# Delta rule, attention and feed-forward: order of VectorE's and ScalarE's work, and one table set for log and exp

**Profile.** How to read it: one execution, slowest core, us unless ns; L and a number is a source line. 1 busy time by engine, 2 the same in 40 slices (tenths; PEclk the granted TensorE clock), 3 DMA queues, 4 the chain that set the end, 5 groups by cost and what they waited for, 6 DMA issues and landing times. The chain is left out here.

```text
span 5682.7 us, 81944 instructions
## 1 busy us (share of the span) xinstructions
PE 4824.2 (85%) x24459; PEld 3104.9 (55%) x24459; DVE 3843.3 (68%) x6409; ACT 2875.2 (51%) x5207; POOL 2330.1 (41%) x3008
## 2 busy tenths in 40 slices
PE   6899758999568999989999899999999786888767
PEld 4566535555336666666666666666666443444433
DVE  5777673222357777777777777777777386888767
ACT  5666361111035655555556555555555325777633
POOL 3466410110225545545555454554545145444300
PEclk8999878999778999999999999999999898999989
DMA  2111005244431111121111211111111023222200
GB/s 65 31 31 31 15 30 210 91 138 158 142 105 52 45 47 43 44 61 52 45 43 51 59 48 46 41 49 50 48 46 40 14 77 88 54 55 54 92 13 26
DMA packets 360251, 345.35 MB, mean 61 GB/s; under 512 B 125313, under 2 KB 257921, under 8 KB 358625
## 3 DMA queue, kind: packets, MB, share of 16 engines
q1 hardware_dynamic: 315200, 269.94, 16.0%
q0 software_dynamic: 44704, 71.14, 4.0%
HBM read 264.76 MB, written 75.89 MB: 60 GB/s over the span
## 5 line engine op out<-in xcount | busy, mean ns | idle before, releaser
L1939 POOL TENSOR_TENSOR delta_rule_suffix<-delta_rule_suffix,delta_rule_prefix 128x256 f32<-128x256 f32 x448 | 498.3, 1112 | 1080.6 <-ACT delta_rule_prefix L2035 828.9
L2316 PE MATMUL delta_rule_level<-delta_rule_qk_second,delta_rule_k_first 128*128 128x128 f32 x3072 | 440.7, 289 | 111.6 <-DVE delta_rule_L_small L2127 104.6
L2316 PEld LDWEIGHTS delta_rule_level<-delta_rule_qk_second,delta_rule_k_first 128*128 128x128 f32 x3072 | 395.0, 199 | 163.3 <-DVE delta_rule_qk_second L2138 115.8
L2292 PE MATMUL delta_rule_proj<-delta_rule_hT,delta_rule_w_qkv 128*128 128x512 f32 x1024 | 466.5, 599 | 0.0
L312 POOL TENSOR_TENSOR scan_hc<-scan_hs,scan_c_rows 128x512 f32<-128x512 f32 x256 | 337.7, 1328 | 235.3 <-DVE scan_hs L479 221.5
L479 DVE TENSOR_TENSOR_SCAN scan_hs<-scan_decay,scan_inp 128x512 f32<-128x512 f32 x256 | 306.2, 1215 | 151.1 <-PE scan_inp L541 82.1
L2138 DVE TENSOR_TENSOR delta_rule_qk_second<-delta_rule_qk,delta_rule_prefix 128x512 f32<-128x512 f32 x448 | 370.7, 827 | 47.9 <-issue 12.8
L2196 DVE TENSOR_TENSOR delta_rule_prefix<-delta_rule_prefix 128x256 f32<-128x256 f32 x448 | 306.1, 683 | 131.2 <-PE delta_rule_level L2304 72.8
L2809 POOL DMA_DIRECT2D attend_k_stack<-parts_dram x384 | 229.3, 599 | 348.9 <-PE attend_scores L2845 314.5
L1930 POOL TENSOR_TENSOR delta_rule_k_first<-delta_rule_qk,delta_rule_suffix 128x256 f32<-128x256 f32 x384 | 304.5, 793 | 160.2 <-PE delta_rule_level L2304 107.5
L2143 DVE SCALAR_TENSOR_TENSOR delta_rule_qk<-delta_rule_proj,delta_rule_conv_w,delta_rule_qk 128x511 f32<-128x511 f32 (+2 forms) x384 | 287.5, 749 | 121.8 <-ACT delta_rule_qk L2014 102.1
(11 more groups left out here) (479 smaller groups left out, 11378.5 us busy)
## 6 DMA issues: line engine op xcount, KB each, us to landing
moe_w_d<-in_w_down SPq DMA_DIRECT2D x39, 512.0 KB, 4.2
scan_c_rows<-bc_dram SPq DMA_DIRECT2D x64, 256.0 KB, 3.8
delta_rule_w_qkv<-in_kda_wq SPq DMA_DIRECT2D x64, 256.0 KB
delta_rule_w_qkv<-in_kda_wk SPq DMA_DIRECT2D x64, 256.0 KB
delta_rule_w_qkv<-in_kda_wv SPq DMA_DIRECT2D x64, 256.0 KB
delta_rule_inv_beta<-beta_dram SPq DMA_DIRECT2D x64, 256.0 KB, 4.1
delta_rule_w_o<-in_kda_wo SPq DMA_DIRECT2D x64, 256.0 KB, 5.0
small_dram<-delta_rule_L_small SPq DMA_DIRECT2D x64, 256.0 KB, 2.0
```

Of the source, the lines that this page charges most:

```text
L1939: pool.tensor_tensor(first, first, whole_second, ALU.mult).then_inc(suffix_done, 1)
L2292: last = pe.matmul(to, w_qkv[p][:, i, k, :], hT[:, b % 2, k, :], start=(k == 0), stop=(k == DT - 1))
L2316: last = pe.matmul(level_ps[(i + 1) % 2][:, c, :], left, qk_second[:, i % 2, :, c * CHUNK // 2:(c + 1) * CHUNK // 2], start=True, stop=True)
```

**Starting point.**

| | before |
|---|---|
| median of 3 runs | 5672.06 us (5664.07 to 5676.34) |
| the profiled execution: its time, its span | 5684.37 us, 5682.7 us |
| TensorE matmul busy | 4824.2 us (85%) |
| VectorE busy | 3843.3 us (68%) |
| ScalarE busy | 2875.2 us (51%) |
| GpSimd busy | 2330.1 us (41%) |
| mean granted TensorE clock | 0.936 |

**Computes.**

```python
# delta rule, for each head (K = 128); t runs over 512 positions
g = -jnp.exp(A_log)[None, None, :, None] * jax.nn.softplus(x @ Wfa @ Wfb + dt_bias)
q, k = l2norm(q) * SCALE, l2norm(k)
S = S * jnp.exp(gt)[..., None]
vd = (vt - jnp.einsum('bhkv,bhk->bhv', S, kt)) * bt[..., None]
S = S + kt[..., None] * vd[:, :, None, :]
o = jnp.einsum('bhkv,bhk->bhv', S, qt)
o = o * lax.rsqrt(var + EPS) * o_norm_w * jax.nn.sigmoid(gate)
...
# feed-forward: activations are quantized by row
scale = 127.0 / jnp.clip(jnp.max(jnp.abs(x), axis=-1, keepdims=True), 1e-05, None)
xq = jnp.clip(jnp.round(x * scale), -128.0, 127.0) / scale
```

**Modification.** In the delta rule the final sum of the inverse is done two slots later on VectorE (`ADD_LAG`), the three steps behind it keep or shift their slots (21 to 23, 23 to 24, 25), the output projection moves from slot 23 to 24 and the third tap of the value convolution from slot 7 to 8. At each level VectorE takes the earlier level's result first and waits for the suffix only afterwards. One step of softplus is done earlier in another form. The table set that holds both log and exp is asked for by name at four places, and the key norm's log moves one slot. In attention the next step's first exponential is issued ahead of the first copy. In the feed-forward the row maximum is taken chunk by chunk, and the rounding of the 1408 columns moves from VectorE to ScalarE, with the final step behind the addition of the tile before.

```diff
+
+
+LN_AND_EXP = "natural_log_exp_and_others"
 
 
 class Scope(ExitStack):
@@ -319,6 +322,7 @@
             @block.scalar
             def _(act):
                 act.wait_ge(a_loaded, 16)
+                act.preload_act_table_set(LN_AND_EXP)
                 act.activation(a_neg[:], a_neg[:], ACT.Exp).then_inc(a_exp, 1)
                 act.wait_ge(params_loaded, 64)
                 act.wait_ge(eps_made, 1)
@@ -1736,9 +1740,9 @@
         GATE_SLOT, KEY_SUM_SLOT, NORM_K_SLOT = 18, 4, 5
         SOLVE_SLOT = 5
         CONV_SLOTS, SILU_SLOTS = (1, 2), (1, 3)
-        V_PROJ_SLOT, V_OUT_SLOT, CONV_V_SLOTS = 3, 4, (6, 6, 7)
+        V_PROJ_SLOT, V_OUT_SLOT, CONV_V_SLOTS = 3, 4, (6, 6, 8)
         SILU_V_SLOT, V_TURN_SLOT, V_COPY_SLOT = 4, 6, 10
-        SQUARE_SLOT, NORM_SLOT, LN_SLOT, EXP_SLOT, GATED_SLOT, OUT_SLOT, ADD_SLOT = 12, 13, 20, 20, 26, 23, 26
+        SQUARE_SLOT, NORM_SLOT, LN_SLOT, EXP_SLOT, GATED_SLOT, OUT_SLOT, ADD_SLOT = 12, 13, 20, 20, 26, 24, 26
         VD_COPY_SLOTS = (1, 4, 6, 10)
         RHS_SLOTS, STATE_SLOTS, KEY_SLOT, SOFTPLUS_SLOT = (0, 3, 6, 8), (2, 5, 7), 8, 4
 
@@ -1753,9 +1757,10 @@
                  (17, "W", "RT", "W", SUB, 3, 0),
                  (17, "R2T", "R", "RT", COPY_A, 3, 0),
                  (19, "W", "R2T", "W", ADD, 4, 1),
-                 (21, TURN_FIRST, None, None, COPY_A, 4, 2),
-                 (23, CORNER_T, None, None, COPY_A, 5, 2),
+                 (23, TURN_FIRST, None, None, COPY_A, 4, 2),
+                 (24, CORNER_T, None, None, COPY_A, 5, 2),
                  (25, CORNER, None, None, COPY_A, 6, 2)]
+        ADD_LAG = 2
         NS = len(steps)
         NC = sum(s[4] == COPY_A for s in steps)
         NV = NS - NC
@@ -2025,9 +2031,10 @@
                             reach(act, k_turned, n)
                             act.activation(k_square[:], qk[p][:, 1, :], ACT.Square).then_inc(squared, 1)
                     elif slot == NORM_K_SLOT:
+                        act.preload_act_table_set(LN_AND_EXP)
+                    elif slot == 6:
                         act.wait_ge(norm_scaled, n + 1)
                         act.activation(k_scale[:], k_scale[:], ACT.Ln).then_inc(norm_ln, 1)
-                    elif slot == 6:
                         act.wait_ge(norm_ln, n + 1)
                         act.activation(k_scale[:], k_scale[:], ACT.Exp, scale=-0.5).then_inc(k_scale_done, 1)
                         act.wait_ge(softplus_done, n + 1)
@@ -2151,6 +2159,9 @@
                         dve.tensor_scalar(u1[:], e[:], 1.0, None, ALU.add).then_inc(u1_done, 1)
                         dve.drain()
                         dve.scalar_tensor_tensor(e[:], u1[:], 1.0, e[:], ALU.subtract, ALU.subtract)
+                        dve.drain()
+                        dve.wait_ge(bank_read[0], 3 * n + 1)
+                        dve.scalar_tensor_tensor(e[:], z[:], 0.0, e[:], ALU.max, ALU.subtract)
                     elif slot in CONV_SLOTS:
                         i = CONV_SLOTS.index(slot)
                         dve.wait_ge(first_tap, 2 * n + i + 1)
@@ -2172,9 +2183,7 @@
                         dve.wait_ge(ln_done, n + 1)
                         dve.scalar_tensor_tensor(lnu[:], u1[:], 1.0, lnu[:], ALU.is_gt, ALU.mult)
                         dve.drain()
-                        dve.tensor_tensor(lnu[:], lnu[:], e[:], ALU.subtract)
-                        dve.drain()
-                        dve.scalar_tensor_tensor(lnu[:], z[:], 0.0, lnu[:], ALU.max, ALU.add).then_inc(softplus_done, 1)
+                        dve.tensor_tensor(lnu[:], lnu[:], e[:], ALU.add).then_inc(softplus_done, 1)
                     elif slot == KEY_SLOT:
                         dve.wait_ge(k_scale_done, n + 1)
                         dve.tensor_tensor(qk[p][:, 1, :], qk[p][:, 1, :], k_scale[:], ALU.mult).then_inc(k_normed, 1)
@@ -2188,19 +2197,18 @@
                         i = (slot - LEVEL_SLOT) // 2
 
                         whole_first = halves(prefix[:], HALVES[i], 0)[:, :, HALVES[i] - 1:HALVES[i]].to_broadcast([P, S // (2 * HALVES[i]), HALVES[i]])
-                        dve.wait_ge(suffix_done, NL * n + i + 1)
                         dve.wait_ge(level_done, (NL + 1) * n + i + 1)
                         dve.drain()
                         if i == 0:
                             reach(dve, to_state, CHUNKS * (n - 2))
+                            dve.copy_predicated(QT[n % 3][:], diag_bits, level_ps[0][:]).then_inc(level_read, 1)
+                        else:
+                            take(i - 1)
+                        dve.wait_ge(suffix_done, NL * n + i + 1)
                         dve.tensor_tensor(halves(prefix[:], HALVES[i], 1), halves(prefix[:], HALVES[i], 1), whole_first, ALU.mult).then_inc(prefix_done, 1)
                         dve.drain()
                         if i + 1 < NL:
                             second_halves(i + 1)
-                        if i == 0:
-                            dve.copy_predicated(QT[n % 3][:], diag_bits, level_ps[0][:]).then_inc(level_read, 1)
-                        else:
-                            take(i - 1)
                     elif slot == STATE_SLOT:
                         dve.drain()
                         dve.wait_ge(level_done, (NL + 1) * (n + 1))
@@ -2222,7 +2230,7 @@
                 def late(slot, n):
                     p = n % 2
                     for i, (at, name, left, right, by, _, _) in enumerate(steps):
-                        if at == slot and by != COPY_A:
+                        if by != COPY_A and slot == at + (ADD_LAG if by == ADD else 0):
                             dve.wait_ge(inv_done, NS * n + i + 1)
                             dve.tensor_tensor(X[p][:], X[p][:], inv_ps[i % 2][:],
                                               ALU.add if by == ADD else ALU.subtract).then_inc(inv_added, 1)
@@ -2932,6 +2940,9 @@
                     if first:
                         for i in range(TPB):
                             exponent(n, j, i)
+                    following = (n, j + 1) if j + 1 < H else (n + 1, 0)
+                    if not last:
+                        exponent(*following, 0)
                     for i in range(TPB):
                         if i % 2 == 0:
                             act.wait_ge(probs_turned, TPB * m + i + 1)
@@ -2939,8 +2950,8 @@
                                 act.wait_ge(weighed, 2 * n + j // GROUP + 1)
                             act.activation(probsT[:, j, i, :], turned[0][:].rearrange("p a b -> p (a b)"),
                                            ACT.Copy).then_inc(even_copied, 1)
-                        if not last:
-                            exponent(*((n, j + 1) if j + 1 < H else (n + 1, 0)), i)
+                        if not last and i > 0:
+                            exponent(*following, i)
 
                 steps(act, step)
 
...
@@ -3233,6 +3249,10 @@
                     sp.dma_start(g["out_dram"][t * P:(t + 1) * P, :], g["x"][:, t, :]).then_inc(x_stored, 16)
                 sp.wait_ge(x_stored, 16 * NT)
 
+            @block.gpsimd
+            def _(pool):
+                pool.memset(round_up[:], ROUND).then_inc(round_made, 1)
+
             @block.vector
             def _(dve):
                 def quantize(t, p):
@@ -3255,16 +3275,18 @@
                         dve.wait_ge(silu_done, t * FC + c + 1)
                         dve.scalar_tensor_tensor(act_rows[:, lo:lo + n], up_ps[j][:, 0:n], scales[:, p, 1:2],
                                                  silu[:, j, 0:n], ALU.mult, ALU.mult).then_inc(act_done, 1)
-                    dve.drain()
-                    dve.tensor_reduce(x_max[:, 1:2], act_rows[:], AX, ALU.max, apply_absolute_value=True)
+                        dve.drain()
+                        dve.tensor_reduce(chunk_max[:, c:c + 1], act_rows[:, lo:lo + n], AX, ALU.max, apply_absolute_value=True)
+                    dve.drain()
+                    dve.tensor_reduce(x_max[:, 1:2], chunk_max[:], AX, ALU.max)
                     dve.drain()
                     dve.tensor_scalar(x_max[:, 1:2], x_max[:, 1:2], QFLOOR, 1.0 / QMAX, ALU.max, ALU.mult)
                     dve.drain()
-                    dve.reciprocal(x_inv[:, 1:2], x_max[:, 1:2])
+                    dve.reciprocal(x_inv[:, 1:2], x_max[:, 1:2]).then_inc(act_inv_ready, 1)
                     dve.tensor_scalar(scales[:, p, 2:3], w_mean[:, 2:3], x_max[:, 1:2], None, ALU.mult)
-                    dve.drain()
-                    dve.tensor_scalar(act_rounded[:], act_rows[:], x_inv[:, 1:2], ROUND, ALU.mult, ALU.add)
-                    dve.drain()
+
+                def take_rounded(t):
+                    dve.wait_ge(act_rounded_done, t + 1)
                     dve.wait_ge(aq_turned, t)
                     dve.tensor_scalar(aq[:], act_rounded[:], ROUND, None, ALU.subtract).then_inc(aq_done, 1)
 
@@ -3282,6 +3304,7 @@
                     activate(t, p)
                     if not first:
                         add(t - 1, 1 - p)
```

(13 more changed lines are left out.)

**After the run.** Faster: a run takes 2.4% less time than it did.

The changed kernel takes 5533.47 us in the median of 4 runs (5528.04 to 5540.95), against 5668.07 us for the kernel before (5662.84 to 5676.34, 4 runs). The ratio is 0.9756, with a 95% interval of 0.9738 to 0.9775: faster by about 135 us, 2.4%. The profiled execution has a span of 5539.3 us, 143.4 us less than the 5682.7 us of before.

A forecast was written before the change was run, and what follows sets the result against it. TensorE was taken to bound the delta rule, busy 85% of the span. Delta rule 58, attention 5 and feed-forward 11 us sum to 74 us, so 5598 us, put at 5602 us for the clock; range 5555 to 5650 us.

The forecast's parts named there:

- The path of a head: Delta rule: the next level's operands come about 1.4 us earlier; net 0.9 us a head, 58 us in all.
- both of its terms: Delta rule, per head: 1.3 us of TensorE's wait gone, against 0.4 us charged for the value convolution's later third tap.
- an idle stretch of VectorE, as I read it: Delta rule: the third tap (0.75 us) moves from VectorE's idle stretch to ahead of the first key product, charged 0.4 us.
- The clock: TensorE: a denser TensorE may be granted a lower clock, so 5598 us was put at 5602 us.
- Feed-forward: Chunked maximum fills most of a 1.52 us idle stretch; longer ScalarE rounding hides the addition: 0.7 us a tile, 11 us.
- Attention: Early exponential fills ScalarE's 1.00 us idle, but its second copy waits for TensorE's transpose: 0 to 0.1 us a step, about 5.
- Table loads in the delta rule: Two or more loads of 1.28 us a head go, on ScalarE, mostly beside a TensorE that never waits for them: 0.

**Why the prediction was wrong.**

The main cause of the measured outcome is one wait of TensorE in each of the 64 heads of the delta rule, and it paid twice: as idle time, and by the lower clock that followed it. It was 1.59 us long and became 0.68 us, because VectorE now does the inverse's sum after the level's work and takes the level's result ahead of the prefix. With these two parts alone the 63 heads took 101.6 us less, of the 116.5 us that the whole change took off them. About 54 us of the 116.5 is the shorter path (0.86 us in a head with no time at half clock in it, times 63). Another 48.7 us is TensorE's clock: the same 13051 matmuls were busy for that much less, as 84.2 us of the heads ran at 1.2 GHz in place of 226.5 us. The last 14 us or so are idle time that the runs don't divide. Of the 143.4 us between the two profiled executions the rest is mostly the feed-forward (20.6 us) and the scan (11.3 us).

- **The path of a head: right in sum.** I forecast 0.9 us a head, and measured 0.86 us (42.60 to 41.74 us). That the sum came out is luck, as both of its terms were too large. I counted 1.3 us of the wait as gone, and it lost 0.91 us: 0.68 us is left, ended by the key product, which now waits for the take. I charged 0.4 us for the later tap of the value convolution. With the step of softplus that moved along, it costs about 0.27 us while log and exponential need a table load each, and nothing is seen of it with the table set that holds both. Nor did the tap leave an idle stretch of VectorE, as I read it: VectorE was busy on both sides of it, and the tap delayed a right-hand side, for which TensorE waited 0.54 us before and 0.38 us after.
- **The clock: the step that failed.** I put no gain from TensorE's clock into the sum, and lowered the gain by 4 us "as a denser TensorE may be granted a lower clock". No run here shows that; the opposite was so. The lower clock came behind idle time. The kernel before, with four useless matmuls put into the wait, took as long as before for a head with no half clock in it (42.61 us), but had 115.2 us at half clock in place of 226.5, and took 5644.5 us, about 30 us less. So the sum lacked a term of some 49 us, and the one correction for the clock had the wrong sign. The mean granted clock of the kernel before, 0.936, asked for that term.
- **Feed-forward: right mechanism, term too small.** I forecast 0.7 us for each of 16 tiles, 11 us. The stretch from first to last silu became 20.6 us shorter, 1.4 us for each of the 15 tile steps in it. In one tile before and one after, VectorE's time from the end of the quantized activations to the first product of the next tile fell from 3.13 to 2.17 us, since the addition of the tile before left it. The end of a tile, from its last product to its quantized activations, fell from 4.30 to 3.86 us, although the rounding takes 1.56 us on ScalarE and took 0.95 us on VectorE. I gave the 0.7 us as one figure, so which of the two I had too small is not known. All kernels with the changed feed-forward took 147.4 to 148.0 us for the stretch, all without it 167.8 to 168.0 us.
- **The scan: left out.** I did not price the table set request at its start. With it 40 table loads of ScalarE are gone ahead of the delta rule, and the delta rule began 11.3 us earlier. The trace shows it, and nothing else was changed there. All kernels with the request began the delta rule at 1618.7 to 1620.2 us, all without it at 1631.5 to 1639.5 us.
- **Attention: right mechanism, nothing to be seen in the time.** I forecast 0 to 0.1 us a step, about 5 us; the stretch became 0.6 us shorter, less than the same code differs by from run to run (621.5 to 631.4 us). ScalarE's idle time moved from the first copy (1.00 to 0.17 us) to the second (0.75 us), which waits for TensorE's transpose as I had read.
- **Table loads in the delta rule: I counted 0.** Four loads a head are left of six. Without the requests, and with the log where it was, the changed kernel takes 5556.7 us, about 22 us more. So they were worth 22 us beside the rest of the change, mostly by making room for the later tap (about 0.27 of the 0.32 us a head). With the requests gone but the log left in its later slot it takes 5736.8 us, as TensorE then waits 2.25 us in nearly every head for a copy that stands behind both loads, with half clock behind that (323.1 us in the heads).

The Trainium skill says in "ScalarE: Activation LUTs", section "Table sets: the hidden batching unit", that one set holds exp and ln, so that a pair of them needs one load. The trace agrees: the pair of the key norm and that of the output norm each have one load in place of two, and the program has 281 loads in place of 448. The Trainium skill puts a switch at about 2.66 us, of which 1.28 us is the load, in "ScalarE: Activation LUTs", section "What ACT_TABLE_LOAD costs". The load agrees; here the rest isn't seen on ScalarE, whose tanh of the gate ends at 3032.54:

```profile
3031.94 0.60 ACT L2072 ACTIVATE delta_rule_gate<-delta_rule_proj 128x512 f32<-128x512 f32 x1
...
3032.56 1.28 ACT L2096 ACT_TABLE_LOAD   x1
...
3033.85 0.69 ACT L2098 ACTIVATE delta_rule_o_square<-delta_rule_seq,delta_rule_eps 128x512 f32<-128x512 f32 x1
```

**What to carry to other kernels.**

Price a wait of TensorE twice: once as idle time, and once by the time at half clock that follows it in the records; where the mean granted clock is below 1, ask which idle time stands ahead of each stretch at half clock. Filling the wait with matmuls that nobody reads is a cheap test of that second price, since it leaves the path as it is. And when two pieces of VectorE's work stand between TensorE and its operands, moving one shows only part of what moving both gives: here 0.44 us a head for the later sum alone, 0.10 us for the whole change without it, and 0.86 us for the later sum with the level's result taken first.

**What was not expected of the hardware.**

- Useless work made the kernel faster: four fp32 multiplications in each of 64 heads (512 matmul records) were put into the wait of the kernel before, and it took about 30 us less. The time at half clock in the 63 heads fell from 226.5 to 115.2 us, and their time from 2762.4 to 2714.1 us.
- Waits of half a microsecond and less can stand ahead of a stretch at half clock too, where several lie close together: with the later sum as the only change, 29 of 34 stretches began 17 to 19 us into a head, in the sequential stage, whose waits are 0.2 to 0.55 us each. In the changed kernel it was 12 of 20. There the wait for VectorE's right-hand side is 0.38 us, against 0.54 us. That these waits bring the stretches about was not tested.
